# Two graph layers on one core: the 19 destination offsets of an iteration are loaded without a bounds assertion

## The chip, the core and the metric

The kernel runs on one core of a Trainium2 chip. The metric is the device time of one execution in microseconds (us); 9304.47 us is the median of two runs of the kernel before. The engines are TensorE (PE in the profile; its weight loads are PEld), VectorE (DVE), ScalarE (ACT), GpSimd (POOL) and SyncE (SP). Each engine has a sequencer that reads its instruction stream, does register arithmetic, branches and register loads by itself, and hands the arithmetic on tensors to the engine behind it. The profile marks what a sequencer does with a q (DVEq).

## The reference

The graph has 12500 nodes of 128 channels and 412500 edges, sorted by destination. Cut to what matters:

```python
x1 = x @ W1.T + b1
x2 = x @ W2.T
deg = segment_sum(ones, dst)[:, None]
agg = segment_sum(x2[src], dst)                 # layer 0
x = layernorm(x + (x1 - x2) * deg + agg)
h = gelu(concat(x[src], x[dst]) @ mlp_w1 + mlp_b1)   # layer 1
ew = sigmoid(h @ mlp_w2 + mlp_b2)
...
x = layernorm(x + segment_sum(xt[src] * norm[:, None], dst) + conv_b)
```

The change lies in layer 0, in the sum over the incoming edges of each node.

## The kernel before, in words

The kernel makes three passes over the edges. Edges are cut into groups of 8 chunks of 128. The first pass (called p0 in the code) treats 5 groups in an iteration and has 81 iterations of one round; the second (p1) computes the edge weights, the third (p2) the weighted sums, each in 101 iterations.

In an iteration of the first pass two of the five groups are "dense": for their 16 chunks VectorE compares node numbers with counters and writes 0/1 tiles (`make_hot`, L1256 to L1262: 32 steps of four or more instructions), TensorE multiplies them into counts (`count_edges`, L735 and L736), ScalarE copies these to SBUF (L974), and TensorE multiplies the counts with all of x, held in SBUF in three bfloat16 parts (L779, 294 matmuls in an iteration). The other three groups are "sparse": GpSimd gathers their source rows from HBM, 24 indirect DMAs in an iteration (L632), VectorE makes a one-hot tile of each unit of four chunks (L1269), and TensorE sums them in units of four (`gathered_sums`, L750). GpSimd has three slots of four rows-tiles, and a slot is free again when TensorE has summed it.

The result of an iteration is 16 narrow sums (6 columns) and 3 wide ones (40 columns). In the next iteration VectorE adds each to the accumulator `acc` at a column that depends on the data (`add_window`, L1284). The 19 column numbers are destination offsets: `load_windows` reads them from the tile `meta` into 19 registers of VectorE's sequencer at the head of each iteration, and once more behind the loop for the last iteration's sums, 82 times in all. After the load come `make_nodes` (L1248 to L1252), then the 32 steps, with the adds between the first sixteen. VectorE, TensorE, ScalarE, GpSimd and SyncE each have a loop of their own; semaphores set who goes first. `make_hot` may be four steps ahead of TensorE (RING).

The head of VectorE's loop body is L1294, its jump back is L1294 too. VectorE's loop of the second pass is L1430. Order of work is the order of the code; no scheduler is at work.

Of the kernel before, what the change touches and what calls it, by code (L numbers as in the profile page):

```python
# [63 lines left out]
def graph_kernel(nc, x, src, dst, W1, b1, W2, mlp_w1, mlp_b1, mlp_w2, mlp_b2, conv_w, conv_b, out):  # L64
# [7 lines left out]
    NPAD = NT * P  # L72
# [33 lines left out]
    with ctx:  # L106
# [980 lines left out]
        def _(dve):  # L1087
# [185 lines left out]
            def load_windows(at):  # L1273
                _, values = nc.values_load_multi_w_load_instructions(
                    meta[0:1, 1, bass.ds(at + DCH, NWIN)].bitcast(I32), engines=[mybir.EngineType.DVE],
                    min_val=0, max_val=NPAD)
                return values

            def add_window(c, i, w):
# [11 lines left out]
            with dve.Fori(0, end0, NB0) as c0:  # L1291
                dve.wait_ge(s_win0, c0 + 1)
                dve.sem_inc(s_gate)
                with dve.Fori(0, NB0) as b:  # L1294
                    c = c0 + b
                    made0 = c * CHAIN0
                    w = load_windows(b * CHUNKS0)
                    make_nodes(b * CHUNKS0, made0 + 4)
                    for ph in range(HALVES):
                        if ph == 1:  # L1300
                            make_keys((b + 1) * CHUNKS0, made0 + 7)
                        for j in range(STEPS):
                            if j % 5 == 0 and j // 5 < UH:
                                make_onehot0(c, b, UH * ph + j // 5)
                            make_hot(c * (HALVES * STEPS) + (STEPS + ph * STEPS + j + 1), (ph + 1) % HALVES, j,
                                     degree_chunks(ph, j))
                            if ph == 0:
                                if j == 1:
                                    dve.wait_ge(s_clear, 1)
                                    dve.wait_ge(s_sumd, c + 1)  # L1310
                                    dve.wait_ge(s_sums, c + 1)
                                for i in range(max(0, j - 1) * NWIN // (STEPS - 1) if j else 0, j * NWIN // (STEPS - 1)):
                                    add_window(c, i, w[i])
# [16 lines left out]
            dve.wait_ge(s_sums, end0 + 1)  # L1330
            dve.sem_inc(s_gate)
            w = load_windows(0)
            for i in range(NWIN):
                add_window(end0, i, w[i])
# [277 lines left out]
```

## Time and profile before

| what | value |
|---|---|
| median of 2 runs | 9304.47 us (9302.9 to 9306.04) |
| the profiled execution's own time | 9313.69 us |
| its span, first to last instruction | 9311.7 us |
| mean granted TensorE clock | 0.719 of full speed |
| VectorE busy, of the span | 5245.8 us (56%) |
| GpSimd busy | 6267.2 us (67%) |
| TensorE busy | 6315.4 us (68%) |

The profile is of one execution. A share of the whole span mixes three passes with different limits, so every duration below is read inside the first pass, which lasts from about 119 to 3456 us. "idle before" is the time in which an engine did nothing ahead of an instruction; "<-issue" behind it says that no other engine ended it, so that the engine's own sequencer was what it waited for. The granted clock has two levels in these rows, 0.50 and 1.00 of full speed (1.2 and 2.4 GHz).

### The profile page before, as it was taken

The numbers are of one execution on the slowest core, as the hardware profiler recorded it, in microseconds if no ns is written. First come the engines' busy times: TensorE is split into PE (matmuls) and PEld (weight loads), VectorE is DVE, ScalarE is ACT, GpSimd is POOL, SyncE is SP. The second block draws the span as 40 slices with busy tenths as digits, with TensorE's granted clock in tenths as the row PEclk, the third lists the DMA queues.
The fourth block names the chain that finished last, engine by engine and source line by source line (L and its number), as shares of the span: only waits on it lengthen the run. The fifth ranks groups of instructions, "written<-read, shape, count | busy, mean of one in ns | idle before, by whom it ended". The sixth has DMA issues, their size and how long they took to land. (4 is left out here: it accounts for less than half of the span.)

```text
span 9311.7 us, 221620 instructions
## 1 busy us (share of the span) xinstructions
PE 6315.4 (68%) x64450; PEld 5558.0 (60%) x64450; DVE 5245.8 (56%) x25185; ACT 2558.6 (27%) x6005; POOL 6267.2 (67%) x6512
## 2 busy tenths in 40 slices
PE   4777777777777766666666666666666657777776
PEld 3666666666666665555555555555555546666665
DVE  7777777777777775333333333333333347777777
ACT  3333333333333334222222222222222221111112
POOL 5555555555555556777777777777777767777775
PEclk7888888888888886555555555555555559999999
DMA  3111111111111135444444444444444446666665
GB/s 104 46 47 45 46 48 46 45 47 46 46 46 46 45 66 155 112 112 113 113 112 112 114 112 112 113 113 113 112 114 113 112 124 179 178 178 178 178 178 142
DMA packets 904348, 945.92 MB, mean 102 GB/s; under 512 B 301996, under 2 KB 744230, under 8 KB 903658
## 3 DMA queue, kind: packets, MB, share of 16 engines
q0 software_dynamic: 261520, 544.21, 21.1%
q1 hardware_dynamic: 353577, 254.51, 9.7%
q10 hardware_dynamic: 288818, 143.56, 5.5%
q14 instruction: 420, 3.44, 0.1%
q8 instruction: 13, 0.21, 0.0%
HBM read 769.12 MB, written 175.69 MB: 101 GB/s over the span
## 5 line engine op out<-in xcount | busy, mean ns | idle before, releaser
L620 POOL DMA_INDIRECT arena<-table,idx x4444 | 4259.1, 958 | 1384.0 <-issue 1352.5
L632 POOL DMA_INDIRECT arena<-in_x_dram,idx x1944 | 1848.7, 951 | 1488.7 <-PE psum L750 885.6
L974 ACT ACTIVATE arena<-psum 128x294 bf16<-128x294 f32 x2608 | 1087.5, 417 | 2138.6 <-PE psum L736 1965.1
L842 PE MATMUL psum<-ident,arena 128*40 128x128 f32 x3248 | 760.6, 415 | 1182.7 <-DVE arena L1204 1182.7
L1447 DVE TENSOR_TENSOR arena<-psum,arena 128x512 f32<-128x512 f32 x404 | 279.4, 692 | 2256.9 <-DMA arena<-table,idx 2249.8
L779 PE MATMUL psum<-arena,y_all 128*128 128x96 bf16 x15876 | 1508.4, 218 | 0.0
L850 PE MATMUL psum<-arena 40*128 40x64 f32 x6464 | 1403.0, 408 | 0.3
L850 PEld LDWEIGHTS psum<-arena 40*128 40x128 f32 x6464 | 1348.0, 317 | 44.4 <-ACT arena L1041 14.8
L779 PE MATMUL psum<-arena 128*128 128x96 bf16 x7938 | 1348.6, 219 | 0.0
L779 PEld LDWEIGHTS psum<-arena,y_all 128*128 128x128 bf16 x15876 | 1271.0, 106 | 48.4
L842 PEld LDWEIGHTS psum<-ident,arena 128*40 128x40 f32 x3248 | 438.7, 145 | 1381.9 <-issue 1231.0
L735 PE MATMUL psum<-arena 128*128 128x98 bf16 x3240 | 601.5, 219 | 938.6 <-DVE arena L1262 931.3
L907 PE MATMUL psum<-arena 128*40 128x128 f32 x6464 | 775.7, 273 | 407.5 <-DMA arena<-table,idx 223.0
L907 PEld LDWEIGHTS psum<-arena 128*40 128x40 f32 x6464 | 680.9, 117 | 443.9 <-issue 442.1
L779 PEld LDWEIGHTS psum<-arena 128*128 128x128 bf16 x7938 | 883.7, 111 | 32.6
L735 PEld LDWEIGHTS psum<-arena 128*128 128x128 bf16 x3240 | 303.4, 105 | 983.6 <-issue 977.2
L1259 DVE TENSOR_SCALAR arena<-arena 128x98 bf16<-128x98 f16 x3240 | 877.7, 271 | 0.0
L1046 ACT ACTIVATE arena<-arena 128x512 f32<-128x512 f32 x404 | 254.4, 630 | 2240.5 <-DVE arena L1447 2240.5
L1258 DVE TENSOR_SCALAR arena<-arena 128x128 bf16<-128x128 f16 x3240 | 853.5, 267 | 8.0 <-PE psum L736 5.6
L736 PE MATMUL psum<-arena 128*128 128x294 bf16 x2608 | 830.1, 319 | 3.6 <-DVE arena L1262 3.2
L1262 DVE TENSOR_SCALAR arena<-arena 128x294 bf16<-128x294 f16 x2608 | 824.7, 316 | 0.0
L1261 DVE TENSOR_SCALAR arena<-arena 128x128 bf16<-128x128 f16 x2608 | 687.7, 264 | 0.2 <-DVE arena L1241 0.2
(217 smaller groups left out, 8629.7 us busy)
## 6 DMA issues: line engine op xcount, KB each, us to landing
edge_rows<-arena ACTq DMA_DIRECT2D x404, 320.0 KB, 2.9
arena<-edge_rows SPq DMA_DIRECT2D x404, 320.0 KB
arena<-table,idx POOLq DMA_INDIRECT x4444
arena<-src_lo SPq DMA_DIRECT2D x406, 160.0 KB
arena<-in_x_dram,idx POOLq DMA_INDIRECT x1944
arena<-x_pad SPq DMA_DIRECT2D x162, 64.0 KB
x_part<-arena ACTq DMA_DIRECT2D x162, 64.0 KB
table<-arena SPq DMA_DIRECT2D x14, 672.0 KB, 5.0
```

The lines of the kernel that those rows point to most:

```text
L620: pool.indirect_dma_start(out=place[:, s, u, :], out_offset=None, in_=table, in_offset=bass.IndirectOffsetOnAxis(idx[:, s, u:u + 1], 0)).t ...
L632: pool.indirect_dma_start(out=rows0[:, k % SLOTS0, u, :], out_offset=None, in_=x, in_offset=bass.IndirectOffsetOnAxis(idx0[:, q:q + 1], 0) ...
L735: nc.tensor.matmul(psum[:, 7, 0:NT], deg_at[:, q, 0:P], deg_at[:, q, P:DEGW], start=False, stop=False)
L736: nc.tensor.matmul(psum[:, j % RING, 0:HALF * SPAN], lo_at[:, j % RING, :], hot[:, j % RING, :], start=True, stop=True).then_inc(s_built, 1)
L779: last = nc.tensor.matmul(psum[:, 4, 0:DCH * SPAN], x_parts[i % 3][:, hi * C:(hi + 1) * C], cnt[:, hi, :], start=(ph == 0 and i == 0), sto ...
L842: last = nc.tensor.transpose(oh_psum(at % 2)[:, u * P:(u + 1) * P], onehot[:, at, u, :], ident[:, :])
L850: last = nc.tensor.matmul(psum[:, 4 + s % 2, u * H:(u + 1) * H], oh_t[:, s % 2, u, :], d_win[:, s, :], start=True, stop=True)
L907: last = nc.tensor.matmul(psum[0:WIN, s, 0:C], onehot[:, s, u, :], rows2[:, s, u, :], start=(u == 0), stop=(u == UNITS - 1))
L974: nc.scalar.activation(cnt[:, half * HALF:(half + 1) * HALF, j * SPAN:(j + 1) * SPAN], psum[:, j % RING, 0:HALF * SPAN].rearrange("p (h d) ...
L1258: nc.vector.tensor_scalar(deg_at[:, q, 0:P], counter[:, 0:P], node_lo[:, k:k + 1], None, ALU.is_equal)
L1259: nc.vector.tensor_scalar(deg_at[:, q, P:DEGW], counter[:, 0:NT], node_hi[:, k:k + 1], None, ALU.is_equal)
L1262: nc.vector.tensor_scalar(hot[:, j % RING, :], counter[:, half * n:(half + 1) * n], key[:, j:j + 1], None, ALU.is_equal).then_inc(s_hot, 1)
```

## The change

One argument is added to the load of the 19 registers: it gives a reason for which no assertion is made at run time. The load itself stays, and so does everything else.

```diff
             def load_windows(at):
                 _, values = nc.values_load_multi_w_load_instructions(
                     meta[0:1, 1, bass.ds(at + DCH, NWIN)].bitcast(I32), engines=[mybir.EngineType.DVE],
-                    min_val=0, max_val=NPAD)
+                    min_val=0, max_val=NPAD, skip_runtime_bounds_check_because="windows are kept within 0 and NPAD")
                 return values
```

On VectorE's sequencer this takes 38 instructions out behind each load: for each of the 19 registers one fused register operation that compares it with the bounds and one assertion. The piece of the difference at the head of the loop of the first pass (L1274 is the load, L1248 the first work of `make_nodes`, which is the next tensor instruction of the engine):

```order
 L1294 ISA
 L1274 TENSOR_LOAD meta
-L1274 ISA x38
 L1248 ISA
 L1248 TENSOR_TENSOR arena<-meta 128x40
```

The 38 instructions between the load and `make_nodes` are gone. The same piece behind the loop, where the last sums are added (L1283 and L1284 are `add_window`):

```order
 L1328 ISA
 L1274 TENSOR_LOAD meta
-L1274 ISA x38
 L1283 ISA
 L1284 ISA
```

The adds follow the load directly. Nothing moves on the other four engines. VectorE's loop body of the first pass has 312 instructions before and 274 after, all code behind it stands 38 or 76 instructions earlier in the stream, and the loops of the second and third pass keep their lengths of 104 and 86.

## Rows read from the trace of the kernel before

**Rows 1.** The page: busy tenths and granted clock in 40 slices, the queue of instructions

```profile
PE   4777777777777766666666666666666657777776
...
DVE  7777777777777775333333333333333347777777
...
POOL 5555555555555556777777777777777767777775
PEclk7888888888888886555555555555555559999999
...
q14 instruction: 420, 3.44, 0.1%
```

**Rows 2.** Waits: engine line waited for, us in total, times, longest us

```profile
PE psum L735 <- DVE arena L1262: 931.3, 262, 10.2
POOL arena L632 <- PE psum L750: 885.6, 171, 10.3
DVE arena L1248 <- issue: 733.9, 81, 9.7
```

**Rows 3.** VectorE by line, 119 to 3440 us: busy, mean ns, idle before

```profile
L1258 DVE TENSOR_SCALAR arena<-arena 128x128 bf16<-128x128 f16 x3240 | 853.5, 267 | 8.0 <-PE psum L736 5.6
L1284 DVE TENSOR_TENSOR acc<-acc,arena 128x6 f32 (+1 forms) x1539 | 247.5, 161 | 44.8 <-ACT acc L980 2.1
```

**Rows 4.** VectorE in order of time, 1020 to 1031 us: start, us, [idle before]

```profile
1021.06 0.29 DVE L1262 TENSOR_SCALAR arena<-arena 128x294 bf16<-128x294 f16 x1
1030.28 0.20 DVE L1248 TENSOR_TENSOR arena<-meta 128x40 int32 x1 [8.93 <-issue]
```

**Rows 5.** Line 1274, 1015 to 1035 us: xcount: ns min/median/max, first and last start

```profile
L1274 DVEq FUSED_REGOPS  x19: 183/183/190, 1024.9 to 1029.9; - x19
L1274 DVEq SEQ_ASSERT  x19: 23/23/23, 1025.1 to 1030.1; - x19
L1274 DVEq TENSOR_LOAD <-meta x1: 1787/1787/1787, 1023.1 to 1023.1; - x1
```

**Rows 6.** VectorE in the first iteration, 118 to 133 us, in order of time

```profile
119.44 0.28 DVE L1262 TENSOR_SCALAR arena<-arena 128x294 bf16<-128x294 f16 x1
126.58 0.20 DVE L1248 TENSOR_TENSOR arena<-meta 128x40 int32 x1 [6.86 <-issue]
...
131.74 0.17 DVE L1284 TENSOR_TENSOR acc<-acc,arena 128x6 f32 x1 [2.15 <-ACT acc L980]
```

**Rows 7.** All engines behind the loop, 3436 to 3480 us, in order of time

```profile
3448.02 5.62 DVE L1284 TENSOR_TENSOR acc<-acc,arena 128x6 f32 x19 [7.44 <-issue]
...
3454.04 0.24 DVE L1341 COPY degn<-psum 128x98 f32<-128x98 f32 x1
3454.71 4.73 PE L797 MATMUL psum<-w_t,acc 128*128 128x128 f32 x28 [14.97 <-DVE degn L1341]
```

**Rows 8.** The jump back of the first pass, line 1294, 1061 to 1065 us

```profile
L1294 DVEq COMPARE_BRANCH  x1: 63/63/63, 1061.3 to 1061.3; - x1
L1294 DVEq FUSED_REGOPS  x1: 85/85/85, 1064.2 to 1064.2; - x1
```

**Rows 9.** The jump back of the second pass, line 1430, 5010 to 5020 us

```profile
L1430 DVEq COMPARE_BRANCH  x1: 56/56/56, 5015.5 to 5015.5; - x1
L1430 DVEq FUSED_REGOPS  x1: 77/77/77, 5015.8 to 5015.8; - x1
```

**Rows 10.** DMA, instruction queue: 1024 to 1065, 1061.4 to 1063, 1064 to 1066 us

```profile
q14 instruction: 5, 0.04, 0.3%
...
q14 instruction: 1, 0.01, 1.4%
...
q14 instruction: 1, 0.01, 1.1%
```

**Rows 11.** DMA, all queues of the second pass, 3640 to 7580 us

```profile
q0 software_dynamic: 151310, 310.12, 28.2%
q10 hardware_dynamic: 258464, 129.13, 11.6%
q1 hardware_dynamic: 76436, 5.69, 1.3%
```

**Rows 12.** VectorE in order of time, 1007 to 1010 us

```profile
1007.89 0.25 DVE L1258 TENSOR_SCALAR arena<-arena 128x128 bf16<-128x128 f16 x1
...
1008.58 0.25 DVE L1258 TENSOR_SCALAR arena<-arena 128x128 bf16<-128x128 f16 x1
...
1009.46 0.13 DVE L1258 TENSOR_SCALAR arena<-arena 128x128 bf16<-128x128 f16 x1
```

**Rows 13.** GpSimd in order of time, 1015 to 1052 us

```profile
1025.01 0.94 POOL L632 DMA_INDIRECT arena<-in_x_dram,idx  x1 [0.30 <-issue]
1035.85 0.94 POOL L632 DMA_INDIRECT arena<-in_x_dram,idx  x1 [9.89 <-PE psum L750]
```

**Rows 14.** Windows: us, PE PEld DVE ACT POOL busy (x), clock, DMA

```profile
1032.70:1037.40 4.70, 4.70 (x38) 4.31 (x39) 4.57 (x30) 1.22 (x3) 1.25 (x2) 0.50 0.00 0
...
1030.30:1071.40 41.10, 29.23 (x425) 27.34 (x425) 30.70 (x181) 14.29 (x38) 22.88 (x24) 0.83 0.17 46
```

## The prediction

> **What bounds the kernel now.** I first read the page's 40 slices [rows 1]. The change touches only the first pass, the first fifteen slices, where no engine is full: VectorE shows 7 tenths, TensorE 7, GpSimd 5. So the next view is the list of waits, to find who stands for whom [rows 2]. TensorE waits 931.3 us for VectorE's 0/1 tiles, GpSimd 885.6 us for a free slot, hence for TensorE. VectorE waits for nobody: its one large item is 733.9 us in 81 waits ahead of L1248, "<-issue", that is for its own sequencer. By line its other idle time in the pass is small, 8.0 us ahead of L1258 and 44.8 us ahead of the 1539 adds [rows 3]. The first pass is therefore one long chain on VectorE: some 32 us of tensor work and 9 us of nothing in each iteration of 41 us. A microsecond cut from VectorE's sequence should shorten the iteration by a microsecond until another engine takes over.
>
> In order of time the nothing lies between the last L1262 of an iteration and L1248 [rows 4]. What the sequencer does in it is told by line: a load of 19 registers, 1.79 us, and then 19 pairs of a register operation (183 ns) and an assertion (23 ns) [rows 5].
>
> **What is removed: the assertions.** The first of the 19 register operations starts at 1024.9, the last at 1029.9: 18 steps in 5.0 us, 0.276 us a step in the unrounded trace (206 ns of work and gaps between). 19 steps are 5.24 us. They lie wholly in the idle time and behind the load, and the next instruction of the sequencer is that of L1248, so the whole 5.24 us is on the path. It counts in 80 iterations. In the first one it doesn't: its first add already waits 2.15 us for ScalarE's clearing of `acc` [rows 6], and an earlier VectorE only waits longer. It counts once more behind the loop, where the adds sit behind 7.44 us of issue and TensorE's next work waits for VectorE's L1341 after them [rows 7]. Sum: 81 x 5.24 = 424 us.
>
> **What is moved: the end of the loop body.** The other part of the 9 us stands before the load. The jump back is issued at 1061.3 and the first instruction after it starts at 1064.2, 2.8 us after the jump ended [rows 8]; in the second pass the same pair is 0.2 us apart [rows 9]. Beside the slow jump stand instruction transfers: five in an iteration of the first pass, one about a microsecond after the jump, one after the body has begun again [rows 10], and none at all through the second pass [rows 11]. A transfer is 3.44 MB / 420 = 8 KB [rows 1], and the timeline counts about 127 instructions of VectorE between the two transfers inside the body, so I take a block to be 128 instructions. They come at about 50, 180 and 305 instructions into the body, each the block after the one just entered. So the body of 312 touches four blocks (about 50, 128, 128 and a rest of 6 to 14), a fifth is fetched ahead of need, and at the jump the first is no longer held: the sequencer waits for it to be fetched again. The second pass's body of 104 crosses one boundary, so it needs two blocks plus the one ahead, three, and they stay. The store thus holds at least three blocks and fewer than five.
>
> The changed body has 274 instructions and starts at the same place: 50, 128, 96. It touches three blocks, with the one ahead four. If the store holds four, the first block is still there at the jump and the wait of 2.8 us becomes 0.2 us. If it holds three, the wait stays. The trace doesn't settle which. I take four, a little above even: a store of four blocks is filled by the before body's five and is the simpler size to address. The worth is 2.6 us in each of 80 jumps, 208 us, with both ends open: 0 if three.
>
> The Trainium skill, "Runtime: NRT & Kernel Launch", section "Instruction fetch mechanics", says that most engines have 32 KiB of instruction memory, 512 instructions, refilled in blocks of 16 KiB, and that a taken branch to a block outside the window waits for a fetch. By its size the store would hold four of the blocks seen here and the 208 us would be gained; by its block size (the trace shows 8 KB, so there the measurement decides) it could lose the first block at the third. The same section has a register load at about 200 ns a register, which would be 3.8 us for 19; the row has 1.79 us. That load stays in both kernels.
>
> **What takes some of it back.** GpSimd gathers on while VectorE idles, and each gather delays VectorE a little when both work (L1258 to L1258 is 0.69 us without and 0.88 us with one beside it) [rows 12]. I put it at 0.15 us a gather, bounds 0 and 0.25 us. Four gathers fall into the idle stretch, the last at 1025.01 [rows 13]. With the idle cut by 5.24 us one more falls beside work, with 7.84 us three more: 12 and 36 us over 80 iterations.
>
> **The sum.** 80 x (5.24 + 2.6) + 5.24 - 36 = 596 us. Against the profiled execution's own 9313.7 us that gives 8718 us; its distance to the median of the runs is 9 us, with no bearing on the saving, so against 9304.5 us it is **8708 us**. The iteration falls from 41.0 to about 33.5 us. Who is next: GpSimd needs 24 x (0.94 + 0.30) = 30 us, and its slots come free early enough; TensorE is busy 29.2 us [rows 14], follows VectorE within a step, and its tail now reaches to about 1 us before the next head. Both fit, with 3 to 4 us to spare. The bounds for this case are 8670 us (no delay by gathers) and 8745 us (0.25 us each, and a few more waits on TensorE).
>
> **Rivals.**
>
> *The refetch stays.* Three blocks are held, or the store is cut so that the block fetched ahead pushes the first one out. For it speaks that nothing in the trace shows a fourth block kept. Then 81 x 5.24 - 12 = 412 us, **8892 us** (8880 to 8905).
>
> *TensorE takes over in part.* In a stretch at clock 0.50 its matmuls fill the time wholly [rows 14]. Of 29.2 us busy, about 8 lie at the lower level, so the iteration is 25.2 us at 1.00 and 50.4 us at 0.50. If half of the work ran at the lower level it would be 37.8 us an iteration, and the time 9304 - 80 x 3.2 = **9050 us**; this decides from about a third. Against it: the low stretch at the head follows the idle gap, and the gap shrinks.
>
> *Slower: the clock stays at its lower level through the first pass*, as it mostly does in the second at 0.5 [rows 1]. 50.4 us an iteration against 41.0 now is 81 x 9.4 = 761 us more, **10065 us**. It turns into a loss when more than 63% of TensorE's work is at 0.50. Against it stands a row: with VectorE ahead as now, the clock is 0.83 over an iteration [rows 14], and a denser TensorE has not been seen to lower it. The Trainium skill, "TensorE: Matmul & The Clock Gate", section "Loop structure matters more than you think", says the opposite of this rival, that idle between matmuls is what brings the lower level.
>
> *The load overlaps.* If `make_nodes` needn't wait for the registers, the 1.79 us go too, 143 us more: 8565 us with the refetch gone, about 8750 us with it in place. The rows show only users of the registers right behind a load, so neither is excluded. *Nothing happens*, because the assertions remain: the order of instructions shows them gone, 9304 us.
>
> **How the numbers follow.** Forecast 0.52; refetch stays 0.36; TensorE in part 0.05; load overlaps 0.03; slower 0.02; nothing 0.02. The likeliest case's own range is 8670 to 8745 us; to leave out no more than 2 in 10 the range must take in the second case, so it is 8665 to 8905 us. A change of 2%, 186 us, is about what a measurement of this kernel can tell from none; all cases but the last two are faster by more, 0.96.
>
> **What the changed profile would show.** No assertions on L1274 and a load of still 1.8 us. Idle ahead of L1248 of about 1.1 us in the forecast, 3.8 us if the refetch stays. One row of L1294 0.2 us after the jump, and instruction transfers in the first pass down from five an iteration to none; five or four and a jump of 2.8 us say three blocks. The first add of the first iteration waits 7 us or more for ScalarE. GpSimd's wait for L750 falls from about 10 us an iteration to 2 or 5. The prediction is wrong if idle time appears on VectorE at L1258 or L1284 with TensorE or ScalarE as the releaser, or if the clock over an iteration falls below 0.8.

## The result, and the profile after

The changed kernel takes **8663.65 us** (median of 2 runs, 8661.19 to 8666.1), 0.9308 of the time before [0.9286, 0.9331]: 641 us less. The forecast was 8708 us in a range of 8665 to 8905, so the time lies 1.35 us below the range's low end; one of the two runs, 8666.1 us, lies inside it. The profiled execution's span fell from 9311.7 to 8663.8 us, by 648 us, where the sum had 596.

The page after, in the lines that answer to [rows 1]: busy tenths and granted clock in 40 slices, and the instruction queue.

```profile
PE   4888888888888666666666666666666667777776
...
DVE  8999999999998633333333333333333367777777
...
POOL 6766766666666577777777777777777767777775
PEclk8999999999999655555555555555555589999999
...
q14 instruction: 19, 0.16, 0.0%
```

The first pass is now 13 slices, in eleven of which VectorE shows 9 tenths, and TensorE's granted clock is a tenth higher in it. Behind it VectorE shows 3 and then 7 tenths, as before. The instruction queue moved 0.16 MB instead of 3.44. The waits, as in [rows 2]:

```profile
PE psum L735 <- DVE arena L1262: 353.0, 411, 5.0
...
POOL arena L632 <- PE psum L750: 253.8, 216, 5.0
...
DVE arena L1248 <- issue: 75.0, 81, 1.8
```

VectorE's 733.9 us ahead of L1248 are 75.0. What VectorE's sequencer does at lines 1274 (whole kernel) and 1294 (1014 to 1016 us), to be held against [rows 5, 8]:

```profile
L1274 DVEq TENSOR_LOAD <-meta x82: 1785/1794/1831, 120.0 to 2799.2; - x82
```

```profile
L1294 DVEq COMPARE_BRANCH  x1: 56/56/56, 1014.7 to 1014.7; - x1
L1294 DVEq FUSED_REGOPS  x1: 85/85/85, 1015.0 to 1015.0; - x1
```

The load is as long as before, the assertions are gone, and the instruction behind the jump starts 0.24 us after it ended (2.89 us before, both means of the 80 jumps). L1248 in the kernel before and in the changed one, by its line (first and last start):

```profile
L1248 DVE TENSOR_TENSOR arena<-meta x81: 199/201/203, 126.6 to 3406.5; 128x40 int32 x81
```

```profile
L1248 DVE TENSOR_TENSOR arena<-meta x81: 199/201/275, 122.0 to 2764.9; 128x40 int32 x81
```

80 iterations in 3279.9 us, 41.0 each, have become 80 in 2642.9 us, 33.0 each. The first one and the tail behind the loop [rows 6, 7], VectorE in order of time, now read:

```profile
121.98 0.20 DVE L1248 TENSOR_TENSOR arena<-meta 128x40 int32 x1 [1.75 <-issue]
...
132.20 0.17 DVE L1284 TENSOR_TENSOR acc<-acc,arena 128x6 f32 x1 [7.38 <-ACT acc L980]
```

```profile
2801.25 0.76 DVE L1284 TENSOR_TENSOR acc<-acc,arena 128x6 f32 x3 [2.18 <-issue]
```

The first L1248 comes 4.6 us sooner and the first add not at all (132.20 against 131.74): its wait for ScalarE grew from 2.15 to 7.38 us. Behind the loop 7.44 us of issue are 2.18. One iteration as a window, to be held against [rows 14] (us, PE, PEld, DVE, ACT, POOL busy, granted clock, DMA):

```profile
1024.00:1057.00 33.00, 28.42 (x436) 26.24 (x433) 30.61 (x179) 14.80 (x39) 23.68 (x25) 0.94 0.21 58
```

### The profile page after: what moved, and what is told of

It is laid out like the page before. It is cut to its first block and busy times, and to the rows that moved or that the text cites. A ratio compares the mean times of both kernels' runs of the same rounds, so it can differ in the third digit from the quotient of the medians.

```text
span 8663.8 us, 218504 instructions
## 1 busy us (share of the span) xinstructions
PE 6230.9 (72%) x64450; PEld 5437.6 (63%) x64450; DVE 5273.5 (61%) x25185; ACT 2559.4 (30%) x6005; POOL 6268.3 (72%) x6512
## 5 line engine op out<-in xcount | busy, mean ns | idle before, releaser
L779 PE MATMUL psum<-arena,y_all 128*128 128x96 bf16 x15876 | 1450.4, 213 | 0.0
L779 PE MATMUL psum<-arena 128*128 128x96 bf16 x7938 | 1299.2, 214 | 0.0
L779 PEld LDWEIGHTS psum<-arena,y_all 128*128 128x128 bf16 x15876 | 1224.1, 103 | 45.2
L779 PEld LDWEIGHTS psum<-arena 128*128 128x128 bf16 x7938 | 854.8, 108 | 27.0
L1262 DVE TENSOR_SCALAR arena<-arena 128x294 bf16<-128x294 f16 x2608 | 854.5, 328 | 0.0
L1258 DVE TENSOR_SCALAR arena<-arena 128x128 bf16<-128x128 f16 x3240 | 827.8, 258 | 12.1 <-PE psum L736 8.5
L736 PE MATMUL psum<-arena 128*128 128x294 bf16 x2608 | 794.4, 305 | 3.4 <-DVE arena L1262 3.1
L1261 DVE TENSOR_SCALAR arena<-arena 128x128 bf16<-128x128 f16 x2608 | 691.2, 265 | 0.2 <-DVE arena L1241 0.2
L859 PEld LDWEIGHTS psum<-arena 128*1 128x1 f32 x6464 | 412.4, 117 | 434.8 <-DVE arena L1466 402.2
```

What stands on the lines that cost most here:

```text
L736: nc.tensor.matmul(psum[:, j % RING, 0:HALF * SPAN], lo_at[:, j % RING, :], hot[:, j % RING, :], start=True, stop=True).then_inc(s_built, 1)
L779: last = nc.tensor.matmul(psum[:, 4, 0:DCH * SPAN], x_parts[i % 3][:, hi * C:(hi + 1) * C], cnt[:, hi, :], start=(ph == 0 and i == 0), sto ...
L1258: nc.vector.tensor_scalar(deg_at[:, q, 0:P], counter[:, 0:P], node_lo[:, k:k + 1], None, ALU.is_equal)
L1261: nc.vector.tensor_scalar(lo_at[:, j % RING, :], counter[:, 0:P], key_lo[:, j:j + 1], None, ALU.is_equal)
L1262: nc.vector.tensor_scalar(hot[:, j % RING, :], counter[:, half * n:(half + 1) * n], key[:, j:j + 1], None, ALU.is_equal).then_inc(s_hot, 1)
```

## The experiments

Twelve kernels in three sessions; each ratio is to runs of the kernel before on the same chip. I speak of *gap* for VectorE's idle time ahead of L1248, of *jump* for the time from the end of the branch back to the sequencer's next instruction, and of *lead* for how long the engine still works on queued instructions when its sequencer has finished the jump (end of the last L1262 less end of the branch). Gap, lead and jump are means over 80 iterations of the profiled execution.

| kernel | us | ratio | gap | lead | jump |
|---|---|---|---|---|---|
| before (profile) | 9304.5 | 1 | 9.09 | 1.14 | 2.89 |
| changed | 8663.65 | 0.9308 | 0.92 | 1.40 | 0.24 |
| e1 padded | 8863.2 | 0.9514 [0.9499, 0.953] | 3.55 | 1.42 | 2.88 |
| e2 before, head aligned | 9044.4 | 0.9713 [0.9697, 0.9729] | 5.77 | 1.83 | 0.27 |
| e3 padded, head aligned | 8676.0 | 0.931 [0.9295, 0.9326] | 1.08 | 1.27 | 0.26 |
| e5 before, jump hinted | 9044.5 | 0.9712 [0.9696, 0.9728] | 5.80 | 1.82 | 0.20 |
| e4 load one step on | 8686.8 | 0.9325 [0.9312, 0.9337] | none | 1.34 | 0.24 |
| e6 changed, few gathers | 8592.4 | 0.9229 [0.9215, 0.9243] | 0.70 | 1.63 | 0.24 |
| e7 before, few gathers | 9272.2 | 0.9956 [0.9941, 0.9972] | 8.77 | 1.38 | 2.81 |
| e8 assertions spread | 8685.9 | 0.9328 [0.9313, 0.9342] | 0.97 | 1.38 | 0.26 |
| e10 load three steps on | 8700.5 | 0.9343 [0.9331, 0.9356] | none | 1.39 | 0.24 |
| e11 before, light TensorE | 9305.7 | 0.9994 [0.9984, 1.0003] | 8.68 | 1.65 | 2.99 |
| e12 changed, light TensorE | 8659.4 | 0.9305 [0.9291, 0.9319] | 0.59 | 1.73 | 0.24 |
| e13 e10, assertions spread | 8704.0 | 0.9349 [0.9336, 0.9361] | none | 1.38 | 0.26 |

### Is it the refetch, and what does it cost?

Four kernels part the two halves of the change. e1 gives the changed body its old length back without an assertion; e2 and e5 keep the assertions and take the refetch away, by the place of the loop's head and by a hint on the jump; e3 is e1 with its head aligned.

```diff
 e1:                 make_hot(...)
+                    for _ in range(2 if j % 5 == 2 else 1):
+                        dve.sem_inc(s_gate)
 e2, e3:
-                with dve.Fori(0, NB0) as b:
+                with nc.Fori(0, NB0, engines=..., head_slot={mybir.EngineType.DVE: 0}) as b:
 e5:
-                with dve.Fori(0, NB0) as b:
+                with nc.Fori(0, NB0, engines=..., hint_back_edge=True) as b:
```

> The changed kernel with 38 semaphore increments (on a counter nobody waits for) spread behind the 32 steps of VectorE's first-pass body, under cover of its queued work: the body has 312 instructions again, with no assertion. Theory A, the instruction store holds four blocks of 128: the body touches four again, the fifth pushes the first out, the jump takes 2.8 us, instruction transfers are five an iteration, and the time is 8664 + 80 x 2.6 = 8872 us (8850 to 8890). Theory B, the slow jump belonged to the assertions and not to the place of the code: the jump stays at 0.2 us and the time at 8664 us (up to 8690 us for the increments themselves).

> The kernel before, assertions and all, with the head of VectorE's first-pass body moved onto the start of a block (a jump over filler ahead of the loop). 312 instructions from a block's start touch three blocks. Theory A: no refetch, jump 0.2 us, 9304 - 80 x 2.6 = 9096 us (9080 to 9110), gap ahead of L1248 from 9.1 to about 6.3 us. Theory B: nothing changes, 9304 us.

> e1_padded with the head of the body on the start of a block. Theory A: the refetch is gone again with the same 312 instructions, 8664 us (8650 to 8690). Theory B: the same time as e1_padded, whatever that is. The difference of e1_padded and this one is the price of the placement alone, in a body without assertions; if it is under 8664 us by more than 10, the place has a value of its own beyond the refetch.

> The kernel before with a prefetch hint for the jump back as the first instruction of VectorE's first-pass body. Theory A: the slow jump is a wait for the first block to be fetched, so a hint that fetches it in time takes most of 2.6 us out of each of 80 jumps, 9096 us (9080 to 9130). If the hint doesn't fetch early enough, 9304 us and a jump of still 2.8 us. Theory B: the jump isn't slow because of a fetch, 9304 us.

e1's jump in its profile, 1000 to 1080 us, and its instruction queue on the page:

```profile
L1294 DVEq COMPARE_BRANCH  x3: 63/63/63, 1009.1 to 1079.8; - x3
L1294 DVEq FUSED_REGOPS  x2: 85/85/85, 1011.9 to 1047.4; - x2
```

```profile
q14 instruction: 420, 3.44, 0.1%
```

The page of e2 has the other value of that row, and so have those of e3 and e5:

```profile
q14 instruction: 20, 0.16, 0.0%
```

Without a single assertion, a body of 312 instructions brings the 2.9 us at the jump and the 420 transfers back; with all of them in, the same length with its head at a block's start has neither. The refetch depends on how many blocks the body touches, not on assertions, and three blocks with one ahead stay: **the store holds four blocks of 128 here**, the forecast's choice. The hint saves as much as the alignment, but not as the expectation has it, by fetching the first block in time: one transfer is left in the first iteration, and none in the later ones. The DMA view of e5 from 130 to 2700 us:

```profile
q14 instruction: 1, 0.01, 0.0%
```

Its transfers in the first iteration come at the same instructions as in the kernel before, and its body of 313 (the hint is one more) touches four blocks; the fifth, fetched ahead in the kernel before, isn't fetched, and the four stay. The Trainium skill, "Runtime: NRT & Kernel Launch", section "Instruction fetch mechanics", gives 512 instructions for such an engine, and these runs agree with that size; its blocks of 16 KiB they don't show, since each transfer is 8 KB and 420 of them are 3.44 MB; there the measurement decides.

The sizes are another matter. Put to the 9304.5 us of before, taking the refetch away saves 268 us (e2, e5), 3.35 us an iteration where the forecast had 2.6; taking the assertions away saves 452 us (e1) where it had 424, or 412 with its deduction for gathers; together they save 644 by the same reckoning (0.9308), not 720. Taken in the other order, with the assertions already gone, the refetch is worth about 190 us (e1 against e3), and the forecast had 184. Two things explain most of this. VectorE's waits in the kernel before have one that the prediction didn't price:

```profile
DVE arena L1249 <- DVE arena L1248: 24.9, 81, 0.3
```

and in e5, where the instructions stand at the same places but stay in the store, it reads:

```profile
DVE arena L1248 <- issue: 471.3, 81, 7.1
...
DVE arena L1249 <- DVE arena L1248: 0.3, 1, 0.3
```

L1249 stands some 50 instructions into the body, where its first block ends: entering the next one costs 0.31 us in each iteration as long as blocks are refetched, and once where they stay. e1 and the changed kernel have no such row. The other is the lead: the gap is the sequencer's way from the jump to L1248 less the lead, and the lead grew by 0.68 us in e5, 0.28 in e1 and 0.26 in the changed kernel. The 25 us of L1249 go in both halves and are counted twice in the 720, and so are 80 x (0.68 + 0.28 - 0.26) = 56 us of lead: 81 us, and 76 are missing, with some 14 us of uncertainty in each ratio. Why the lead grew stays open.

### What do the gathers take, and what sets the lead?

```diff
 e6 (changed), e7 (before):
-                    for u in range(UNIT):
+                    for u in range(1):
 e11 (before), e12 (changed):
-            PER = 3 * HALF
+            PER = 2 * HALF
...
-                        hi = ph * HALF + i // 3
+                        hi = ph * HALF + i // 2
```

> The changed kernel, with one of the four gathers of each unit of the first pass left out three times out of four (only the first is issued, and TensorE waits for that one), so three quarters of the gathered rows are missing. Together with the same edit of the kernel before it prices what the gathers take from VectorE. Theory C (the gathers' delay, 0.15 us each, as the prediction has it): VectorE's work of 32.0 us an iteration falls by up to 72 x 0.15 = 11 us, the saving between the two edited kernels is larger than the 641 us of the whole ones, by about 27 us. Theory D (the gathers delay little, and the prediction's deduction of 36 us was the error): the work falls by 2 us an iteration at most, and the saving between the two is 424 + 212 + 5 = 641 us within 10. Theory E (the gathers set how far the sequencer is ahead at the jump): with few of them the lead is the same in both kernels, and the saving is 21 us smaller, about 620 us.

> The kernel before with the same edit: one gather of each unit of four, three quarters of the gathered rows missing. Its time is the run above plus 668 us by theory C, 641 by D, 620 by E. The gap ahead of L1248 stays at about 9 us by all three, and the jump at 2.9 us.

Both leave out three quarters of the gathered rows. With few gathers the change saves 680 us (9272.2 less 8592.4), 39 more than with all; by ratios it is 32 more. VectorE's waits in e7 and then e6, over the first pass:

```profile
DVE arena L1248 <- issue: 708.9, 81, 9.3
DVE arena L1249 <- DVE arena L1248: 24.9, 81, 0.3
DVE arena L1258 <- PE psum L736: 19.9, 65, 0.4
```

```profile
DVE arena L1248 <- issue: 57.4, 81, 1.6
```

From e7 to e6 an iteration falls by 8.63 us: 8.07 of gap, 0.31 of L1249, 0.25 of waits for TensorE, and nothing is left over. From before to changed it falls by 8.03: 8.17 of gap and 0.31 of L1249, and 0.45 us are taken back, while waits for TensorE hardly move. Theory C, then: the gathers that come to lie beside work take most of 0.45 us an iteration, 36 us. The traces give the price of one. Of the 24 gathers of an iteration 4.1 lie in idle time of VectorE before, 2.8 in e1 and 0.7 in the changed kernel, and VectorE's work, the iteration less all idle time, is 30.56, 30.69 and 30.92 us: 0.11 us for each gather that moves beside work, where the forecast had 0.15. With few gathers it is 30.25 us in both kernels. Taken as a mean over the 18 gathers left out, the price is lower: 0.68 us of work in the changed kernel, 0.04 us each, and 0.31 us in the kernel before. Why the mean is so far below the price of those that move stays open.

> The kernel before with a third of TensorE's matmuls of L779 left out (the last of the three parts into which x is split), so that TensorE is done with each step sooner. Theory R (what holds the sequencer back ahead of the jump is the wait for L736 four steps earlier, so TensorE's pace sets the lead): the lead goes from 1.14 to 1.8 us in nearly every iteration, the gap ahead of L1248 from 9.09 to 8.4 us, the time from 9311 to about 9255 us. Rival G (GpSimd's gathers or the queue's depth set it): lead, gap and time as before, within 15 us.

> The changed kernel with the same third of L779 left out. Theory R: the lead goes from 1.40 to 1.8 us, the gap from 0.92 to 0.5 us, and VectorE's 8 us of waits for L736 vanish: 8620 us; what the change saves between the two lighter kernels is 0.26 us an iteration less than between the whole ones, 620 us instead of 641. Rival G: 8664 us and 641 us.

Both leave out one of three parts of x's product. The lead rose nearly as theory R has it, to 1.65 and 1.73 us, so what TensorE does bears on it; the gap fell by 0.41 and 0.33 us. The times didn't follow: 9305.7 us where R gave 9255, 8659.4 where it gave 8620, and 646 us between them where it gave 620. VectorE's waits in e11, then e12, over the first pass, tell where it went:

```profile
DVE arena L1248 <- issue: 701.2, 81, 9.4
DVE arena L1258 <- PE psum L736: 32.7, 107, 1.0
```

```profile
DVE arena L1248 <- issue: 48.9, 80, 1.5
DVE arena L1258 <- PE psum L736: 30.3, 82, 1.1
```

A lighter TensorE is *more* often late (5.6 us before, 8.5 in the changed kernel): with a third of L779 gone the remaining steps lie at other places of its program. I had expected these waits to vanish. The edit changes both how much TensorE does and where its steps stand, and the lead also rose with few gathers (1.14 to 1.38 us in e7, 1.40 to 1.63 in e6). That the lead depends on TensorE's program is shown; that its pace alone sets it, and which step would, is not.

### Can the rest of the gap be had, and must the assertions go?

```diff
 e4 (changed; in e10 at j == 2, with the adds from step 4 on):
-                    w = load_windows(b * CHUNKS0)
                     make_nodes(b * CHUNKS0, made0 + 4)
...
                             make_hot(...)
+                            if ph == 0 and j == 0:
+                                w = load_windows(b * CHUNKS0)
 e8 (changed; e13 is e10 with the same; both with the head aligned):
-                                    add_window(c, i, w[i])
+                                    add_window(c, i, nc.s_assert_within(w[i], 0, NPAD))
```

> The changed kernel with one line moved: the load of the 19 registers stands behind `make_nodes` and the first `make_hot` step of an iteration instead of at its head. In the changed kernel VectorE's sequencer is 1.40 us ahead of its engine at the jump, needs 1.8 us for the load and some 0.5 us around it, and the engine idles 0.92 us ahead of L1248. Theory L (the gap is the sequencer's path from the jump to L1248 less its lead; a load behind queued work is hidden): L1248 follows the last L1262 at once, the load's 1.8 us lie under L1248 to L1262, which take about 2 us, and 80 x 0.92 = 74 us go: 8590 us. Theory M (the lead is used up at any place of the body, for the sequencer is hardly ahead there): the idle time moves to the instruction behind the load, and the time stays within 15 us of 8664. A loss would say that the load waits for the engine's queue to drain: then 1.8 us or more of idle stand behind it, 8740 us.

The gap is gone, and the kernel is no faster: 0.9325 [0.9312, 0.9337], or 8676 us. VectorE in order of time in e4:

```profile
1015.34 0.19 DVE L1248 TENSOR_TENSOR arena<-meta 128x40 int32 x1
...
1017.02 0.48 DVE L1262 TENSOR_SCALAR arena<-arena 128x294 bf16<-128x294 f16 x1
1018.58 0.26 DVE L1258 TENSOR_SCALAR arena<-arena 128x128 bf16<-128x128 f16 x1 [1.07 <-PE psum L736]
```

The row names TensorE as the releaser, but the L736 it means had long ended, and the load runs from 1016.7 to 1018.5. TensorE in the same stretch, and line 1274:

```profile
1015.66 0.29 PE L736 MATMUL psum<-arena 128*128 128x294 bf16 x1
```

```profile
L1274 DVEq TENSOR_LOAD <-meta x1: 1795/1795/1795, 1016.7 to 1016.7; - x1
```

It is the load again, one step further on. Of its 1.8 us the queued instructions up to the end of L1262 cover 0.8. The waits that VectorE has in this row over the pass:

```profile
DVE arena L1258 <- PE psum L736: 116.8, 142, 1.3
```

The 80 directly behind the load make up 93 us of them, where the gap had 75.0: theory M.

> The changed kernel with the load of the 19 registers behind the third `make_hot` step of an iteration, and the adds from step 4 on instead of step 2. [...] Theory S (the sequencer's lead is the number of instructions behind the last wait that really had to be waited for): three steps further on, with TensorE's tiles ready, the lead is 8 to 10 instructions of 0.16 to 0.2 us, 1.4 to 1.8 us, and the load's 1.8 us show as 0 to 0.4 us: 8595 to 8620 us. Theory T (VectorE has reached TensorE, which takes whatever is cut): 8655 to 8690 us, with waits of TensorE's own behind it.

Theory S's number was wrong: 8700.5 us, not 8595 to 8620. The idle time stands behind the load once more, in e10 at 1000.57 us with the load at 998.7:

```profile
1000.57 0.48 DVE L1258 TENSOR_SCALAR arena<-arena 128x128 bf16<-128x128 f16 x1 [1.12 <-PE psum L736]
```

This stretch is one of the long ones. Over 80 iterations the engine had 1.20 us of queued work when the load began, where e4 had 0.76, and the idle time behind the load was 0.72 us, where e4 had 1.16: the sequencer is further ahead there, as theory S has it, by less than it needs. The time doesn't follow. An iteration is 0.44 us longer than in the changed kernel (33.38 against 32.94 us, the first left out), although the waits that the profile names are 0.06 us shorter in sum; short idle pieces ahead of the adds, which this edit moved as well, are 0.27 us more, and VectorE's own work is 0.24 us more. Theory T has the time nearly right by another cause than it names. What the later load alone would give stays open, since load and adds moved together. Neither of the two later places for the load beats the head of the iteration, and of the kernels that leave no work out none beats the changed one.

> All 19 assertions are back, but each stands directly ahead of the add that uses its offset, instead of all of them behind the load; the loop's head is aligned, so that its body of 312 instructions of VectorE touches three blocks as the changed kernel's does. Theory P (an assertion costs only where the sequencer has no queued work ahead of it): no idle time is added, 8664 to 8685 us. Theory Q (each costs its 0.276 us wherever it stands, since the sequencer is the bound throughout): 9044 us, the time of the kernel before with its head aligned. Between them: if the sequencer is ahead in the tail of an iteration by less than before, the gap ahead of L1248 grows from 0.92 us to at most 2.3 us, 8775 us.

> The load behind the third step as in the first of these four, the 19 assertions back, each directly ahead of its add, and the loop's head aligned so that the body touches three blocks. Theory S: within 15 us of the first of these four, 8600 to 8630 us. If the sequencer needs its whole lead for the load and the 0.28 us of each assertion is then uncovered for the adds that follow at once: 0.28 to 0.8 us more an iteration, up to 8690 us.

e8 has all 19 assertions of an iteration back and keeps 0.9328 [0.9313, 0.9342] against 0.9308 [0.9286, 0.9331] of the changed kernel; its gap is 0.97 us. Of the 5.24 us nearly all is covered, which is theory P, though at the range's edge by the median, some 5 us of it in the tail, where the adds stand alone. e13 is within 4 us of e10. What an assertion costs depends on where it stands.

## Why the prediction was right, and where it was wrong

- **VectorE's sequencer bounds the pass**: right. A cut of 8.2 us in the gap shortened the iteration by 8.0 us, and no other engine took over.
- **Assertions, 5.24 us an iteration on the path**: right in the rows (none left, load unchanged). From the kernel before to e1 gap and lead together fell by 5.26 us.
- **First iteration and tail**: right in kind. The first add waited 7.38 us for ScalarE; the second L1248 is 7.1 us early where the sum had 7.84, and the tail gave 4.7 us where it had 5.24.
- **The store holds four blocks**: right, shown by e1, e2, e3 and e5 from both sides. The reason given for it, that four is the simpler size, was hardly one, and the prediction called it a little above even: that part is luck.
- **The sum of an iteration, 5.24 + 2.6 us**: this is the step that failed. It took the gap to shrink by the assertions and the wait at the jump alone (measured 5.26 and 2.65) and put two terms at nothing. One is the 0.31 us at L1249, which stood as 24.9 us in the waits of the kernel before, as "VectorE waits for VectorE", and was passed over. The other is the lead, which grew by 0.26 us and whose growth no row of before had. With them an iteration fell by 8.03 us, where the forecast with its gathers had 7.39: 0.64 us more, 51 us in 79 iterations. The two ends took 0.9 us off and the rest of the kernel gave 1.6, together the 51 or 52 between 648 and 596. Which of the two terms was too small depends on the order: with the refetch in place the assertions are worth 452 us where the forecast had 412, and the refetch then 190 where it had 184; with the assertions in place the refetch is worth 268.
- **Gathers, -36 us**: right in kind and near in size: 3.4 more beside work, where the sum had 3, at 0.11 us each and not 0.15, and the whole taken back is 0.45 us an iteration, as forecast. That the total agrees to the hundredth is luck, since it holds small waits that the forecast didn't have.
- **The range**: its low end of 8670 us, widened to 8665, came from the forecast with the gathers at nothing. It had no allowance for an iteration that falls by more than 5.24 + 2.6 us; that left the time 1.35 us outside.
- **Rivals**: the refetch stayed only where the body was made long again (e1, 8852 us put to 9304.5, against 8892 forecast for it). TensorE did not take over, its clock over the iteration rose from 0.83 to 0.94, and the load doesn't overlap. The Trainium skill, "TensorE: Matmul & The Clock Gate", section "Loop structure matters more than you think", had the sign right against the rival that was slower: less idle, more clock.

## What to carry to other kernels

A body that is a few instructions longer than the store keeps costs more than its jump shows: look for transfers of instructions in each iteration, count blocks from where the loop's head lies, and try the head's alignment or a hint on the jump before touching the work; here either gave 268 us with every assertion kept. Put a run-time assertion directly ahead of its use in a loop where the engine has queued work, rather than in a row behind the load. And price the smallest waits of an engine for itself: 0.3 us in each of 81 iterations was half of what this forecast missed. Last, two halves of a change don't add up when either alone removes the same wait; say in which order each is priced.

## What the runs showed of the hardware

- VectorE's instructions come in blocks of 8 KB, 128 instructions (420 transfers, 3.44 MB); four are kept (e1, e2, e3). A body that touches four and has a fifth fetched ahead pays 2.65 us more at the jump (2.89 against 0.24 us), and in the kernel before 0.31 us where its second block is entered. With a hint on the jump (e5) the fifth isn't fetched.
- A load of 19 registers takes 1.79 us, 0.094 us a register, and each pair of register operation and assertion 0.276 us of the sequencer.
- In each profile here the sequencer was between 0.8 and 2.2 us ahead of VectorE at the jump, by 4 to 10 instructions. The mean, 1.14 us before, was another one with less work for TensorE (1.65), with fewer gathers (1.38) and without the refetch (1.83); what fixes it is open.
- A wait laid to TensorE (93 of the 116.8 us in e4) was the load of registers of the engine's own sequencer: it had come later than the semaphore that the row names.
- A gather that came to lie beside VectorE's work rather than in its idle time lengthened that work by 0.11 us (before, e1, changed).
